# Second stage of a two-layer token tower: sixteen expert-row products issued in three units of the walk instead of one

## The edit

The sixteen products of a group are cut at 0, 5, 10 and 16 and issued in three units that follow each other: five in the unit before the one in which all were issued, five in that one, and six in the unit after it. VectorE reads the sum one unit later. In residues of four units, with FFN_AT = -2, `add_up` moves from unit 2 to units 1, 2 and 3, and `add_group` from unit 3 to unit 0. ScalarE's halves stay in units 0 and 1. The wait for the scaled rows asks for as many as the part adds, and the wait for the read of the group before stands ahead of the first part only.

```diff
+UP_CUTS = (0, 5, 10, GS)
...
-            def add_up(y, _):
+            def add_up(y, i):
                 q, g = divmod(y, GROUPS)
+                lo, hi = UP_CUTS[i], UP_CUTS[i + 1]
 
                 def f(s, par):
                     group = GROUPS * (LATE * s + q) + g
-                    wait(pe, group_added, group)
-                    for j in range(GS):
-                        if j % 4 == 0:
-                            pe.wait_ge(up_scaled, GS * group + j + 4)
+                    if i == 0:
+                        wait(pe, group_added, group)
+                    pe.wait_ge(up_scaled, GS * group + hi)
+                    for j in range(lo, hi):
                         m = pe.matmul(U[:, 0:P], ident[:, :], rows[:, g * GS + j, P:2 * P],
-                                      start=(j == 0), stop=(j == GS - 1))
-                    m.then_inc(group_upped, 1)
+                                      start=(j == 0), stop=(j == GS - 1), skip_group_check=True)
+                    if hi == GS:
+                        m.then_inc(group_upped, 1)
                 return f
...
-            late = walk_pieces(add_up, FFN_AT + 8)
+            late = walk_pieces(add_up, FFN_AT + 7, range(len(UP_CUTS) - 1))
...
             late = walk_pieces(down, FFN_AT, range(4)) + walk_pieces(gelu_in_, FFN_AT + 4) + walk_pieces(weigh, FFN_AT + 5) \
-                + walk_pieces(add_group, FFN_AT + 9)
+                + walk_pieces(add_group, FFN_AT + 10)
```

## The computation

```python
def _L0_ffn_ref(queries, Wq, bq, keys, w_down_embed, w_up_embed):
    ...
    indices = jnp.take_along_axis(all_idx, best_pos, axis=-1)   # 8 heads x 8 experts a token
    w_down = w_down_embed[indices]
    w_up = w_up_embed[indices]
    x = jnp.einsum('nd,nhkd->nhk', q_tok, w_down)
    x = jax.nn.gelu(x)
    vals = x * jax.nn.softmax(best_s, axis=-1)
    out = jnp.einsum('nhk,nhkd->nd', vals, w_up)
    return out.reshape(N, T, D)

h = _L0_tok_ref(x, L0_tok_W)
h = h + _L0_attn_ref(_layernorm(h), ...)
h = h + _L0_ffn_ref(_layernorm(h), ...)
h = h + _L1_attn_ref(_layernorm(h), L1_attn_gamma, L1_attn_w_qkv, L1_attn_w_out)
h = h + _L1_ffn_ref(_layernorm(h), ...)     # attention over the 16 best scores
```

## The kernel as it stood

| what | before |
|---|---|
| median of 3 runs, us | 8264.01 (8253.27 to 8264.97) |
| the profiled execution's own time, us | 8257.04 |
| its span in the trace, us | 8254.9 |
| TensorE busy, granted clock over the span | 82%, 0.855 |
| VectorE, ScalarE, GpSimd busy | 77%, 46%, 51% |
| products of `add_up` (L1585), instructions and busy us | 4096, 523.6 |

### Its profile

The page is one execution under the profiler, slowest core; times in us unless marked ns, Lnnn a source line. Parts: engine busy times, 40 slices in busy tenths (PEclk is TensorE's granted clock), DMA queues, the critical chain, the costliest instruction groups (busy, mean ns, idle before and its releaser), DMA issues.

```text
span 8254.9 us, 146597 instructions
## 1 busy us (share of the span) xinstructions
PE 6775.9 (82%) x43408; PEld 4572.8 (55%) x43408; DVE 6342.3 (77%) x27797; ACT 3796.4 (46%) x11186; POOL 4204.0 (51%) x4365
## 2 busy tenths in 40 slices
PE   7888787888878788886248888888888888998999
PEld 3444444444444444444226666666666666666676
DVE  5878787887878787886235888788888888888886
ACT  3444444444444444443224555455555554555452
POOL 1555555555555555556677655555555556555000
PEclk9989999998999899997568888888888888888895
DMA  1222222222222222223333322222222222222000
GB/s 48 82 77 81 79 81 78 80 79 74 80 79 81 78 80 79 75 82 93 105 105 103 90 69 69 70 74 79 74 67 68 71 72 81 72 67 66 4 3 2
DMA packets 255364, 597.82 MB, mean 72 GB/s; under 512 B 73512, under 2 KB 120748, under 8 KB 254384
## 3 DMA queue, kind: packets, MB, share of 16 engines
q0 software_dynamic: 198656, 541.33, 22.5%
q1 hardware_dynamic: 55856, 46.42, 1.8%
HBM read 568.59 MB, written 18.87 MB: 71 GB/s over the span
## 4 chain that ended last, share of the span: by engine, by line
PE 26%; DVE 11%; issue 7%; POOL 4%; ACT 4%; DVEq 0%; DMA 0%; SPq 0%; ACTq 0%; POOLq 0%
PE U L1585 4%; PE SA L1490 4%; PE FO L1558 4%; POOL rows L1418 4%; PE AO L1499 3%; PE FT L1513 2%; ACT rows L1682 2%; PE AT L1513 2%; DVE rows L1854 2%; PE R L1447 2%; DVE f_s L1801 2%; DVE top_b L1808 1%; DVE f_s L1809 1%; PE SF L1546 1%; DVE a_nmax L1790 1%
## 5 line engine op out<-in xcount | busy, mean ns | idle before, releaser
L434 POOL DMA_INDIRECT rows<-experts_dram,fm_of x2048 | 1971.7, 963 | 1102.6 <-issue 606.8
L1418 POOL DMA_INDIRECT rows<-experts_dram,fm x2048 | 1977.4, 966 | 1010.5 <-issue 590.0
L1641 ACT ACTIVATE a_p<-SA,a_nmax 128x512 f32<-128x512 f32 x512 | 352.2, 688 | 1181.7 <-DVE a_nmax L1790 1181.6
L1854 DVE CUSTOM_DVE_ANT_0 rows<-rows,fm 128x128 f32<-128x128 f32 x2048 | 595.4, 346 | 293.6 <-DMA rows<-experts_dram,fm 282.1
L1490 PE MATMUL SA<-k_t_seq,q_t_seq 64*128 64x512 f32 x1024 | 696.3, 766 | 150.0 <-ACT a_p L1641 139.4
L1796 DVE MAX8 top_a<-SF 128x8 f32<-128x512 f32 x512 | 357.5, 698 | 567.2 <-PE SF L1546 516.1
L1499 PEld LDWEIGHTS AO<-v_a_seq,a_pt 128*128 128x128 f32 x4096 | 600.0, 218 | 240.1 <-issue 137.2
L1546 PE MATMUL SF<-k_f_seq,q_f_seq 64*128 64x512 f32 x1024 | 724.8, 795 | 0.6 <-ACT f_e L1657 0.5
L760 ACT ACTIVATE rows<-rows,val 128x128 f32<-128x128 f32 x2048 | 694.6, 402 | 44.7 <-DVE val L1030 44.7
L1585 PE MATMUL U<-rows,ident 128*128 128x128 f32 x4096 | 523.6, 290 | 190.8 <-ACT rows L1682 190.8
L689 ACT ACTIVATE nn<-np 128x128 f32<-128x128 f32 x512 | 158.4, 309 | 1128.6 <-DVE np L906 1128.6
(11 more groups left out here) (243 smaller groups left out, 14302.6 us busy)
## 6 DMA issues: line engine op xcount, KB each, us to landing
rows<-experts_dram,fm_of POOLq DMA_INDIRECT x2048
rows<-experts_dram,fm POOLq DMA_INDIRECT x2048
mid<-rec_of SPq DMA_DIRECT2D x64, 192.0 KB, 2.1
fm_of<-mid SPq DMA_DIRECT2D x32, 192.0 KB
pe_rows<-pe_dram SPq DMA_DIRECT2D x64, 64.0 KB, 1.7
fm<-mid SPq DMA_DIRECT2D x32, 128.0 KB
out<-h_mid_seq SPq DMA_DIRECT2D x64, 64.0 KB
hidden<-fm_of SPq DMA_DIRECT2D x32, 64.0 KB
```

The costliest lines, as they stand in the source:

```text
L434: pool.indirect_dma_start(out=rows[:, j, :], out_offset=None, in_=d["experts"], in_offset=bass.IndirectOffsetOnAxis(ap=idx_of(fm[mp])[:, j ...
L1418: pool.indirect_dma_start(out=rows[:, j, :], out_offset=None, in_=d["experts"], in_offset=bass.IndirectOffsetOnAxis(ap=fm[:, q, P + j:P + ...
L1854: own.mark(V.tensor_tensor_reduce(row, row, fm[:, q, 0:P], 1.0, 0.0, ALU.mult, ALU.add, xd[:, j:j + 1]))
```

## Expected

No engine is full in the second stage; the one that ends a unit changes. Net gain 0.7 us a group at low clock, 2.8 at high; taken as 1.15, times 128 groups, about 147 us: 8117 us, from 7990 to 8270.

## Measured

Run time went down by 3.4%.

The kernel became faster: 7982.94 us (median of 3 runs, 7967.72 to 7995.68) against 8264.01, a ratio of 0.9663 with a 95% interval of 0.9633 to 0.9693, or 281 us less. The first stage is as before: TensorE is busy for 3135 us of the first 4000, and for 3127 before.

The account below looks back on a forecast made before the run.

Parts of the forecast that it names:

- the unit crowded by the sixteen products: Second stage, unit where TensorE ends last: the change takes 2.45 us out of it, at 0.223 us a product.
- the five early products: Five products, 1.12 us, moved to the unit of half clock on the chain: cost 2.13 us there, a loss of 1.0.
- VectorE's whole wait for scores: Unit of the sixteen products: VectorE stands still for the next scores, 393.8 us of 3000, about 4.1 us a group.
- the other outcome: Unit of half clock: if the steadier work keeps the clock high there, the net gain is 2.8 us a group.
- The gain of six products moved to the unit that VectorE ends: Six products, 1.34 us, go to a unit that VectorE ends and should be hidden there: gain 1.34 us.
- the later read: VectorE's later read of the sum frees some 0.35 us of the unit that VectorE ends.
- all 128 groups: Multiplier of the sum: 1.15 us a group, times 128 groups, about 147 us gained.
- The strongest way to the other side: First five products wait for the sum read, TensorE idles, clock stays low: 0.7 us a group lost, 8350 us; slower 0.15.

## Review

### Why the prediction was wrong in size

The direction was right, and the unit crowded by the sixteen products was one of two causes. The other, TensorE's clock, stood in the forecast's sum as a loss. The change gained 281 us where 147 were forecast (7983 us; 8117 was forecast, from 7990 to 8270).

The words used here: the walk repeats every four units, and a group is the 16 expert rows that are added in one such round. Unit 2 is the one that held all sixteen products, unit 1 the one ahead of it and unit 3 the one behind it; the change has five, five and six products in units 1, 2 and 3, and VectorE's read of the sum in unit 0.

**The main cause.** The change mends two slow units of the four. Unit 2 lost eleven of its sixteen products and went from 8.79 to 6.72 us. Unit 1, most of which ran at half clock before, runs at full clock behind the five products that it received, and went from 8.70 to 7.64 us. Put in one after the other, the parts of the gain are these. Moving only VectorE's read of the sum took the kernel from 8258 to 8214 us: 44 us. Adding to that, with all sixteen products still in one unit, five and six products that nothing reads in the units beside it (so that TensorE had the change's work there) took the gain to 156 us. These products do nothing that is used, and the granted clock between 4500 and 7300 us went from 0.85 to 0.94 with them: the 112 us are the clock's, net of what the eleven products cost. The rest, up to 281 us, 125 us, is the relief of the crowded unit. Each gain is a difference of medians against runs of the kernel before on the same chip. The shares hang on this order: with fifteen of the sixteen products left out of the kernel before (3.35 us a group, where the change takes 2.45 out of that unit), and nothing else changed, the gain was 229 us at a clock of 0.81, so relief that is put in first can be worth more than 125. Neither the fill without the relief (156 us) nor the relief without the fill (229 us) reaches the 281 of both.

**The step that failed.** The forecast charged the five early products as a loss: they leave a unit of full clock (1.12 us) for one of half clock (2.13 us), 1.0 us lost a group. Issued early alone, with everything else in place, the five made the kernel 188 us faster: unit 2 lost 1.18 us, near the 1.12 that the forecast had, and unit 1, which was to become 2.13 us longer, became 0.44 us shorter (8.26 us, 8.70 before). Their cost was judged rightly (five such products, added to the kernel before, took 2.04 us in the chain of waits) and their effect was left out of the sum: the clock, at 1.2 GHz after a gap, rises to 2.4 GHz while they run, and the products behind them in that unit take 3.65 us instead of 6.79. Those five added products, pure extra work, made the kernel 118 us faster by themselves. The half clock was not a fixed property of the unit, as the forecast's sum had it: it began where TensorE stood still just before, and it ended sooner with the five products there. In the trace of before, the gap is seen between the unit's scores and the rest of its products:

```profile
6112.20 0.45 PE L1568 MATMUL FT<-ident,f_o 128*128 128x128 f32 x1 [2.25 <-ACT f_pt L1663]
6112.44 1.94 PE L1447 MATMUL R<-xn_t,w_qkv 128*128 128x512 f32 x2
```

TensorE stood still for 2.25 us, until ScalarE had scaled eight rows and copied `f_pt`, and the product R, which takes 1.02 to 1.13 us at full clock, took 1.94; the granted clock fell at 6110.59 us, within the gap. The Trainium skill, in "TensorE: Matmul & The Clock Gate", section "HAM oscillation — how this bites in real kernels", describes such a fall after idle time between bursts of products; the trace agrees in kind, with these numbers, though TensorE waits here for ScalarE and not, as there, for a DMA. The gap is no single case: of 78 falls of the granted clock between 4600 and 7300 us, 74 lie in this place of unit 1, and with the five added products 69 of 70 still do. The products do not close the gap; they bring the clock back sooner behind it.

The forecast also put VectorE's whole wait for scores, 4.1 us a group, behind the sixteen products. The trace of before has 2.12 us of it there, ahead of unit 3; the other 1.95 us stand ahead of unit 2, behind the unit at half clock. With fifteen products left out the first part went to 0.1 us and the second stayed at 1.9; with the five added products the second went to 1.1 and the first stayed at 1.7.

**What was right.** The forecast did name the other outcome, 2.8 us a group if the steadier work keeps the clock up, and then took 1.15 as a mean that leaned to the low clock. The four units of a group lasted 30.78 us before and 28.00 after, 2.78 less; the granted clock between 4500 and 7300 us went from 0.84 to 0.92. The gain of six products moved to the unit that VectorE ends, with the later read, was forecast at 1.69 us a group, which by its 128 groups is 216 us; that part alone measured 218 us.

**A second step that was off.** The sum counted all 128 groups. 802 of 4096 instructions of these products run ahead of the full walk, where GpSimd's gathers have 48.7% of the chain of waits, so about 103 groups count. 2.78 x 103 is 286 us, near the 281 measured. The agreement of the six late products with the forecast is therefore luck: it hides a larger gain a group (218 / 103 = 2.1 us), part of which is again the clock, 0.91 in that run. So is that of the later read, forecast at 0.35 us a group, 45 us, and measured at 44 us alone: the forecast took the 0.35 us from waits of VectorE behind the read, and these were still there after the change (23.5 us in 68 waits before, 20.8 in 74 after, between 4500 and 7500 us).

**The strongest way to the other side** was that TensorE would stand still for the read of the sum, which now ends only a unit ahead of the first five. That wait exists (idle time of TensorE's weight loads ahead of these products after the change, total us and times, between 4500 and 7300 us):

```profile
  DVEq L1890: 37.0, 58
```

37.0 us for some 100 groups is under 0.4 us a group, in a unit where the products behind it run at full clock nearly always (31 of 33 FO blocks, the eight products of the second attention that stand in each unit; 5 of 27 before). It did not turn the outcome.

**Where relief ends.** With fifteen of the sixteen products left out of the kernel before, the crowded unit was as short as in the change (6.74 us, 6.72), but the unit ahead stayed at half clock (8.63 us; 7.64 in the change), and the kernel gained 229 us, 52 less than the change with all its products. The shares of the chain that ended last, on the page of the kernel before and then of the changed one, say what is left (in per cent of the whole span; the chain reaches back to the start of the second stage, at about 3960 us, and so comes to about half of it):

```profile
PE 26%; DVE 11%; issue 7%; POOL 4%; ACT 4%; DVEq 0%; DMA 0%; SPq 0%; ACTq 0%; POOLq 0%
```

```profile
DVE 18%; PE 15%; issue 9%; POOL 5%; ACT 2%; DVEq 0%; DMA 0%; SPq 0%; ACTq 0%; POOLq 0%
```

VectorE now leads, and is busy for 901 us of 1000 in the middle of the stage. Its waits for scores, which this change shortened from 393.8 to 146.1 us in 3000, are the part that a further smoothing of TensorE's work could still take; no run tried it.

**What stays open.** The two halves of the split overlap (188 and 218 us alone, 281 together). That both lift the clock of the same unit is shown, how the overlap of 125 us divides between clock and relief is not. The 112 us of the clock are net of what the eleven extra products cost, and that run also gives the rows back to GpSimd a unit later; the lift without these was not measured. Why the later read alone gains 44 us is open too: with it, unit 1 became 0.73 us shorter at a granted clock of 0.85 (0.84 before).

### What to carry to other kernels

Where engines walk in lockstep, a block of work that one engine does in one step of several is worth cutting, with its parts laid into steps that another engine ends or in which this one waits. For TensorE, ask of each stretch at half clock what stood still ahead of it: work put right behind that gap costs its own time at half clock and can give back the clock of what follows in the unit (here 2.04 us paid and 3.14 won), so that the level of a row is not to be used as a constant when the change alters what stands there. A count of groups for a sum is to be taken from the stretch in which the mechanism holds.

### What was not expected of the hardware

Five float32 products of 128 x 128 by 128 that nothing reads, added to each group, lowered the time from 8257.6 to 8139.3 us and raised the granted clock from 0.84 to 0.92 between 4500 and 7300 us. Taking fifteen of sixteen useful products out lowered the clock to 0.81.
